# Router logits: token blocks as the stationary matmul operand, gating weights as the moving one

**Profile.** The page is one execution under the profiler, slowest core; times in us unless marked ns, Lnnn a source line. Parts: engine busy times, 40 slices in busy tenths (PEclk is TensorE's granted clock), DMA queues, the critical chain, the costliest instruction groups (busy, mean ns, idle before and its releaser), DMA issues.

```text
span 639.6 us, 10415 instructions
## 1 busy us (share of the span) xinstructions
PE 632.1 (99%) x3690; PEld 550.9 (86%) x3690; DVE 464.7 (73%) x925; ACT 234.6 (37%) x500; POOL 275.4 (43%) x261
## 2 busy tenths in 40 slices
PE   8999999999999999999999999999999999999997
PEld 7688888988889888888888888888888888888886
DVE  3789887759876698767977689766987669575444
ACT  4745544332343324333242333324233332432221
POOL 2527576325533356233653346423562335423342
PEclk9999999999999999999999999999999999999999
DMA  7457562532315324333335232253151431242100
GB/s 206 100 178 218 162 169 44 201 101 73 83 35 182 109 67 99 111 107 119 68 68 188 70 117 66 34 200 108 67 98 38 162 109 46 53 133 101 66 2 33
DMA packets 112512, 67.04 MB, mean 105 GB/s; under 512 B 80981, under 2 KB 102254, under 8 KB 112462
## 3 DMA queue, kind: packets, MB, share of 16 engines
q1 hardware_dynamic: 111374, 65.61, 35.4%
q10 hardware_dynamic: 1088, 0.79, 0.4%
HBM read 55.66 MB, written 10.42 MB: 103 GB/s over the span
## 4 chain that ended last, share of the span: by engine, by line
PE 92%; DVE 3%; DMA 1%; issue 1%; ACT 1%; POOL 1%; SPq 1%; POOLq 0%; ACTq 0%; DVEq 0%
PE gate_ps L399 9%; PE gate_ps L398 9%; PE y_ps L397 9%; PE up_ps L399 9%; PE up_ps L398 9%; PE gate_ps L397 9%; PE y_ps L398 9%; PE up_ps L397 9%; PE y_ps L399 9%; PE f_ps L545 3%; PE up_ps L406 1%; PE f_ps L582 1%; SPq L277 1%; PE f_ps L584 1%; DMA xs<-t_rows 1%
## 5 line engine op out<-in xcount | busy, mean ns | idle before, releaser
L1358 POOL TENSOR_TENSOR hidden<-hidden,cb 128x512 f32<-128x512 f32 x128 | 193.3, 1511 | 288.6 <-DVE hidden L1162 245.6
L880 ACT ACTIVATE hidden<-gate_ps 128x512 f32<-128x512 f32 x136 | 81.3, 598 | 295.0 <-PE gate_ps L399 294.9
L1158 DVE SCALAR_TENSOR_TENSOR hidden<-hidden,gate_ps 128x512 f32<-128x512 f32 x136 | 92.7, 682 | 97.5 <-ACT hidden L880 97.2
L397 PE MATMUL y_ps<-W,hs 128*128 128x256 f32 x544 | 154.2, 283 | 0.6 <-DVE hs L1168 0.6
L398 PE MATMUL y_ps<-W,hs 128*128 128x256 f32 x544 | 151.5, 278 | 0.0
L399 PE MATMUL y_ps<-W,hs 128*128 128x256 f32 x544 | 151.2, 278 | 0.0
L1168 DVE TENSOR_TENSOR hs<-hidden,hs 128x512 fp32r<-128x512 f32 x136 | 105.6, 777 | 22.6 <-ACT hs L887 22.2
L397 PEld LDWEIGHTS y_ps<-W,hs 128*128 128x128 f32 x544 | 102.2, 188 | 7.4 <-issue 1.6
L397 PE MATMUL gate_ps<-xT,W 128*128 128x512 f32 x272 | 107.3, 394 | 0.0
L399 PE MATMUL gate_ps<-xT,W 128*128 128x512 f32 x272 | 107.1, 394 | 0.0
L399 PE MATMUL up_ps<-xT,W 128*128 128x512 f32 x272 | 106.9, 393 | 0.0
(11 more groups left out here) (164 smaller groups left out, 641.1 us busy)
## 6 DMA issues: line engine op xcount, KB each, us to landing
cb<-c_rows SPq DMA_DIRECT2D x64, 512.0 KB, 4.5
blocks<-in_x_dram SPq DMA_DIRECT2D x28, 128.0 KB, 2.9
xin<-in_x_dram SPq DMA_DIRECT2D x7, 512.0 KB, 3.7
t_rows<-blocks SPq DMA_DIRECT2D x28, 128.0 KB, 2.7
xs<-t_rows SPq DMA_DIRECT2D x7, 512.0 KB, 3.6
out_dram<-x SPq DMA_DIRECT2D x7, 512.0 KB, 5.8
p_rows<-blocks SPq DMA_DIRECT2D x28, 80.0 KB, 2.3
stage<-in_L_ffn_w_gate_dram SPq DMA_DIRECT2D x16, 128.0 KB, 2.7
```

What stands on the lines that cost most here:

```text
L397: mm(ps, lh, rh, start=first and i == 0, stop=False)
L880: af(ew[:, i, :], gate_ps[:, i, :], ACT.Tanh, scale=0.5).then_inc(tanh_done, 1)
L1158: V_.scalar_tensor_tensor(out=ew[:, i, :], in0=ew[:, i, :], scalar=1.0, in1=gate_ps[:, i, :], op0=ALU.add, op1=ALU.mult).then_inc(silu_don ...
L1358: pg.tensor_tensor(h[:, i, :], ew[:, i, :], cb[:, pair % PLACES, (e - 1) % 2, :], ALU.mult) \
```

**Old kernel.**

| what | value |
| --- | --- |
| time, median of 3 runs (640.98 to 641.42) | 641.28 us |
| the profiled execution: its own time | 641.74 us |
| its span in the trace | 639.6 us |
| granted TensorE clock in that run | 0.999 |
| PE (TensorE matmul) busy | 632.1 us, 99% of the span |
| DVE / ACT / POOL busy | 73% / 37% / 43% |
| PE's share of the chain that ended last | 92% |
| lines 582 and 584 (logits) in that chain | 1% each |
| PE idle, waiting for the copy into `zT` (line 849) | 0.2 us, once |
| copies of line 849, eight groups of four | 267 ns each |

**Task.**

```python
def _L0_ffn_ref(x, gate_w, w_gate, w_up, w_down, sw_gate, sw_up, sw_down):
    xf = x.reshape(-1, d)                                # 4096 x 256
    logits = _l2norm(xf) @ _l2norm(gate_w).T             # 4096 x 16
    scores = jax.nn.sigmoid(logits)
    topk_scores, topk_idx = jax.lax.top_k(scores, K)     # K = 8
    topk_w = topk_scores / jnp.sum(topk_scores, axis=-1, keepdims=True)
    combine = jnp.sum(jax.nn.one_hot(topk_idx, E, dtype=xf.dtype) * topk_w[..., None], axis=1)
    g = jnp.einsum('nd,edh->neh', xf, w_gate)
    u = jnp.einsum('nd,edh->neh', xf, w_up)
    y = jnp.einsum('neh,ehd->ned', jax.nn.silu(g) * u, w_down)
    routed = jnp.einsum('ned,ne->nd', y, combine)
    shared = jax.nn.silu(xf @ sw_gate) * (xf @ sw_up) @ sw_down
    return (routed + shared).reshape(b, l, d)
```

**Modification.** The two operands of the logits are exchanged. For each of the four blocks of 128 tokens there are four matmuls (two halves of the feature axis, high and low part of the tokens), each with a 128 x 128 block of tokens as the stationary operand and 32 or 16 columns of `G` moving. The logits land with tokens along the partitions, in the place from which `sum_logits` reads. The copies of `read_z`, the transpose of `turn_z` and their two semaphores go; `gw_n`, which lived in `zT`, gets a tensor of its own.

```diff
             def logits(c):
                 pe.wait_ge(t2_hi, upto(c, 2, 2))
                 pe.wait_ge(t2_lo, upto(c, 2, 2))
...
-                for k in range(KD):
-                    mm(f_ps[0:2 * E, 0, :], G[:, k, :], xT[:, par, HI, k, :], start=k == 0, stop=False)
-                for k in range(KD):
-                    ins = mm(f_ps[0:E, 0, :], G[:, k, 0:E], xT[:, par, LO, k, :], start=False, stop=k == KD - 1)
+                for j in range(TILES):
+                    t = slice(j * P, (j + 1) * P)
+                    both = f_ps[:, 0, 2 * E * j:2 * E * (j + 1)]
+                    for k in range(KD):
+                        mm(both, xT[:, par, HI, k, t], G[:, k, :], start=k == 0, stop=False)
+                        ins = mm(both[:, 0:E], xT[:, par, LO, k, t], G[:, k, 0:E], start=False, stop=k == KD - 1)
                 ins.then_inc(routed_z, 1)
-
-            def turn_z(c):
-                pe.wait_ge(z_read, upto(c, 1, 1))
-                turn(f_ps[:, 0, 0:TILES * 2 * E], zT[:, 0:P], ident[:]).then_inc(z_turned, 1)
...
-            def read_z(c):
-                act.wait_ge(routed_z, upto(c, 1, 1))
-                for j in range(TILES):
-                    ins = af(zT[j * 2 * E:(j + 1) * 2 * E, 0:P], f_ps[0:2 * E, 0, j * P:(j + 1) * P], ACT.Copy)
-                ins.then_inc(z_read, 1)
...
             def sum_logits(c):
-                dve.wait_ge(z_turned, upto(c, 1, 1))
+                dve.wait_ge(routed_z, upto(c, 1, 1))
```

More of the change, by code:

```diff
@@ L18 @@
 HI, LO = 0, 1
-PE_AT = dict(scores=(0, .5), attend=(5.5, 6), logits=(12,), turn_z=(12.5,), turn_c=(14.5,))
-ACT_AT = dict(exps=(1.5, 2), probs_hi=(5,), t2_hi=(11.5,), read_z=(12.5,), tanh_scores=(13,), combine_rows=(15,))
+PE_AT = dict(scores=(0, .5), attend=(5.5, 6), logits=(12,), turn_c=(14.5,))
+ACT_AT = dict(exps=(1.5, 2), probs_hi=(5,), t2_hi=(11.5,), tanh_scores=(13,), combine_rows=(15,))
 DVE_AT = dict(maxes=(.5, 1.5), swap_p=(2,), sum_reciprocal=(3.5,), probs_lo=(5,), residual=(6, 6.5),
@@ L117, in xattn_moe_kernel @@
         h = hidden[:, 1]
-        zT = sb("zT", [TILES * 2 * E, D])
+        gw_n = sb("gw_n", [E, D])[:]
         STAGES = 3
@@ L151, in xattn_moe_kernel @@
         ctxTt = hidden[:, 1, 1, 0:KD * B * PAD].rearrange("p (k c) -> p k c", k=KD)
-        gw_n = zT[0:E, 0:D]
         mask_in = cT[:].bitcast(U8)[:, 0:S // P * KEYS].rearrange("p (t k) -> p t k", k=KEYS)
@@ L178, in xattn_moe_kernel @@
          rsummed, p_turned, p_hi, p_lo, attended, x2_made, ln2_stats, ln2_rstd, inv_norms, ln2_done, t2_turned, t2_hi,
-         t2_lo, routed_z, z_read, z_turned, z_summed, tanh_z, scores_set, topped, rest_set, picked, combined, c_turned,
+         t2_lo, routed_z, z_summed, tanh_z, scores_set, topped, rest_set, picked, combined, c_turned,
          c_read, bn_step, pool_step, std_step, norm_step) = (
@@ L183, in xattn_moe_kernel @@
                              "x2_made", "ln2_stats", "ln2_rstd", "inv_norms", "ln2_done", "t2_turned", "t2_hi",
-                             "t2_lo", "routed_z", "z_read", "z_turned", "z_summed", "tanh_z", "scores_set", "topped",
+                             "t2_lo", "routed_z", "z_summed", "tanh_z", "scores_set", "topped",
                              "rest_set", "picked", "combined", "c_turned", "c_read", "bn_step", "pool_step", "std_step",
@@ L649, in front @@
                     logits(c)
-                if due(PE_AT, "turn_z", at):
-                    turn_z(c)
                 if due(PE_AT, "turn_c", at):
@@ L684, in _ @@
             gate(0, 0)
-            turn_z(0)
             up(0, 0)
@@ L896, in front @@
                     write_t2_hi(c)
-                if due(ACT_AT, "read_z", at):
-                    read_z(c)
                 if due(ACT_AT, "tanh_scores", at):
@@ L939, in _ @@
             read_a_rest(0)
-            read_z(0)
             tanh_scores(0)
```

**Outcome.** The kernel now needs 0.9% more time.

The changed kernel takes 647.22 us (median of 6 runs, 646.19 to 648.26), the kernel before 641.41 us (6 runs beside it, 640.98 to 642.33). The ratio is 1.009, with a 95% interval of 1.0075 to 1.0105: slower by 5.8 us. The profiled execution took 646.41 us, with a span of 644.6 us where the kernel before had 639.6.

The account below looks back on a forecast made before the run. TensorE was taken to bound the kernel. Per chunk, 1.84 to 1.92 us added less 1.05 removed; over eight chunks 6.3 to 7.0 us, less a 0.2 us wait: about 6.4 us slower, 647.7 us, range 645.2 to 650.8.

Parts of the forecast that it names:

- The step of the sum that priced the new matmuls: Logits, per chunk: sixteen narrow matmuls at 0.115 to 0.12 us each, 1.84 to 1.92 us added.
- That TensorE bounds the kernel: Whole kernel: TensorE, busy for 99% of the span, passes the logits' cost nearly whole into the time.
- The loads set the pace: Sixteen narrow logits matmuls per chunk: their 128-column weight loads, not the tiny streams, set 0.115 to 0.12 us each.
- The slope between a 32-column and a 128-column load: Weight loads before the change: 107 and 189 ns, so 0.85 ns a column and 0.11 us a whole load.
- the down matmuls' step of 0.115 us: Down matmuls, with 128-column loads, follow each other at 0.115 us; taken as equal to the load's 0.11 us.
- What the removal saves: Transpose and copies gone, wide matmuls aside: 0.12 us of TensorE in each of eight chunks, plus a 0.2 us wait once.
- the wait: First chunk: TensorE held up once, for 0.2 us, by the copies that go from ScalarE.
- That load and stream might follow each other: Rival, narrow logits matmuls: no overlap when the stream is short, some 0.03 us more each, near 651 us; no separate chance.
- That these loads might go at 0.064 us: Rival, narrow logits matmuls: loads at the two small transposes' pace, sixteen cost 1.02 us, time 640.8 us; no separate chance.

**Why the prediction was right.**

The step of the sum that priced the new matmuls was a little too dear; the others held.

**What slowed the kernel is the weight load of the sixteen narrow matmuls.** The old form loaded 32 or 16 columns of weights and let 512 tokens stream behind them, four times a chunk, 0.93 us. The new one loads 128 columns sixteen times, each for a stream of 32 or 16 columns, and takes 1.78 us, one load every 0.1115 us. With loads cut to 64 columns and the same moving columns, the step fell to 0.0585 us, and the ratio to the kernel before fell from 1.009 to 0.9985. With 128 moving columns behind every load in place of 32 or 16, the step stayed at 0.112 us.

**That TensorE bounds the kernel, so that its cost passes whole into the time: held.** Its busy time grew by 5.3 us and the span by 5.0 us. In one run with the sixteen matmuls done twice, the time rose by 25.4 us (673.7, against the 648.3 that the changed kernel would take by its ratio on that chip); less an estimated 11.75 us lost in stretches at half the clock, that is 13.7 us for 14.2 us of matmuls.

**The loads set the pace, at 0.115 to 0.12 us each: right in kind, a little too dear.** The slope between a 32-column and a 128-column load gave 0.85 ns a column; halving the load gave 54 ns for 64 columns, 0.84. The estimate had taken the down matmuls' step of 0.115 us as the floor and as a second sign of the load's pace. It is neither: a down matmul also streams 256 columns, and half of the 0.23 us of a 512-column matmul is 0.115 us too, so that the stream alone would give that step. That it lies so near the load's 0.1115 us was luck; the slope was the sounder source. At 0.1115 us a chunk pays 1.78 us, not 1.84 to 1.92; over eight chunks the mid-value was 0.8 us too high. The time came out 0.5 us under the forecast (647.2 against 647.7), and the 0.3 us between the two is less than the runs of one kernel differ.

**What the removal saves, 1.2 us: held, within a wide interval.** With the wide matmuls kept and the copies and the transpose left out, the time was 0.9 to 2.5 us below the kernel before, and the trace showed the transpose as 0.11 us of TensorE. The ScalarE copies, 8.5 us of work in all, were nearly free, since TensorE had waited for them for only 0.2 us.

**The full sum from the traces.** 8 x (1.78 - 0.93 - 0.11) = 5.9 us, less 0.2 us for the wait, is 5.7 us; the medians differ by 5.8.

**The two rivals fell.** That load and stream might follow each other, near 651 us, is refuted by the 128 moving columns that cost nothing. Its price, 0.03 us a matmul, came from no row: at the 0.23 us of 512 columns, 32 and 16 columns are 0.014 and 0.007 us, 1.4 us over 128 matmuls, which gives 649 us. The forecast's range, 645.2 to 650.8, would have held that as well, so the time alone could not have told the two apart. That these loads might go at 0.064 us, as the loads of two small transposes did, would have given 640.8 us; at 128 columns they took 0.1115. The Trainium skill's "TensorE: Matmul & The Clock Gate", section "Back-to-back issue gap", gives an isolated matmul of up to 64 moving columns about 25 ns, and says that in a stream of load and matmul pairs both set the spacing. By the isolated figure alone sixteen would be an estimated 0.4 us. The 1.78 us of the trace agree with the second statement in that the load counts, but here up to 128 moving columns added nothing to the load.

**What to carry to other kernels.**

Price an fp32r matmul in a series by the larger of two things: the columns it loads, here at 0.87 ns each (111.5 ns for 128), and the columns it moves, here at 0.45 ns each (0.23 us for 512). So a full load weighed as much as some 250 moving columns. These rates are for this format and the full clock: the attention's matmuls on plain float32, 128 columns loaded and 154 moved, follow each other at 0.13 us in the kernel before (503.34 to 503.87 in four steps), more than either rate gives. Swapping the operands to save a transpose turns a long stream behind a short load into a short stream behind a full load, and here sixteen full loads cost 0.85 us more than four wide streams, against a transpose of 0.11 us. Work removed from an engine with room, or a shorter path to a step that waits its turn in its engine's order, gave nothing back here that could be seen.

**What the runs showed of the hardware.**

TensorE's clock fell to 1.2 GHz while the engine had no idle time in its records (busy for 3.60 of the 3.60 us from 31.80 to 35.40, ahead of the first fall). With the narrow matmuls done twice, 3.6 us of them on end, it fell in the last third of that stretch, or just behind it, in four of eight chunks; the low spells cost an estimated 12 us of 673.7. In the profiled execution of the kernel with 128 moving columns, 651.86 us where its other runs took 646.4 to 648.5, it fell once, in the second chunk's logits:

```profile
101.54 0.30 PE L586 MATMUL f_ps<-G,xT 128*128 128x128 f32 x1 [1.88 <-DVE xT L1055]
...
102.12 0.28 PE L587 MATMUL f_ps<-G,xT 128*128 128x128 f32 x1
102.23 0.37 PE L586 MATMUL f_ps<-G,xT 128*128 128x128 f32 x1
102.40 0.42 PE L587 MATMUL f_ps<-G,xT 128*128 128x128 f32 x1
```

And the window behind it (its length; the busy time of PE, PEld, DVE, ACT and POOL; the granted clock; the DMA share; GB/s):

```profile
102.30:109.10 6.80, 6.80 (x22) 5.76 (x22) 1.70 (x3) 0.60 (x1) 1.99 (x2) 0.50 0.10 17
```

There TensorE had first stood idle for 1.88 us, waiting for the tokens. In the profiled execution of the changed kernel the granted clock is 1.00 in the mean, so that the 5.8 us are not made of such spells. One of its six runs had 0.997, a clock drop whose place was not traced. So had one of the ten runs with 64-column loads, at 645.86 us the longest of them. In 29 runs beside these, 19 of the kernel before and ten with the wide matmuls put back, no clock was below 0.999. Three low runs of 21 with sixteen matmuls a chunk (these two and the one of 651.86 us) against none of 29 suggest that the swap brings the drops, but are too few to show it. What makes the clock fall there was not tried.
